# Value products of cross attention: both heads of a pair in one matmul, row sums from ScalarE's exponentials

**Profile.** One profiled execution on the slowest core, in us unless ns is written; L12 is line 12 of the kernel. 1 busy time (PEld: TensorE's weight loads), 2 busy tenths in 40 slices (PEclk: granted clock), 3 DMA queues, 4 the chain that ended last, 5 costly groups with the idle time before them and its releaser, 6 DMA issues.

```text
span 272.4 us, 7261 instructions
## 1 busy us (share of the span) xinstructions
PE 223.6 (82%) x2889; PEld 186.7 (69%) x2889; DVE 164.3 (60%) x344; ACT 131.2 (48%) x299; POOL 128.7 (47%) x98
## 2 busy tenths in 40 slices
PE   1599999999999396773992699995999998988660
PEld 1466768778887285762581589995999987876550
DVE  2764845868777132477687989553949646343512
ACT  1226756876775305463583145738876433323300
POOL 2767179985779993014000800898999200000000
PEclk9999999999999958996896589999899999999997
DMA  7818902244042244000004030058540000000002
GB/s 223 198 8 278 342 3 96 82 138 156 11 148 77 95 141 154 2 4 1 2 0 156 6 150 2 0 156 308 168 146 4 0 2 2 2 2 2 4 8 79
DMA packets 18168, 22.87 MB, mean 84 GB/s; under 512 B 3449, under 2 KB 15825, under 8 KB 18129
## 3 DMA queue, kind: packets, MB, share of 16 engines
q1 hardware_dynamic: 18130, 22.33, 25.1%
HBM read 21.79 MB, written 0.52 MB: 82 GB/s over the span
## 4 chain that ended last, share of the span: by engine, by line
PE 40%; POOL 23%; DVE 13%; issue 9%; ACT 7%; DMA 4%; SPq 2%; PEld 0%; PEldq 0%; DVEq 0%; ACTq 0%; POOLq 0%
PE ps L895 11%; POOL wp L490 10%; PE ps L912 9%; POOL stage L488 5%; POOL wp L486 3%; PE ps L759 3%; DMA brow<-in_L_ffn_b_dram 2%; DMA stage<-in_L_ffn_w_dram 2%; PE ps L860 2%; PE ps L647 2%; PE ps L938 2%; PE ps L636 2%; POOL hp L490 1%; DVE we L1482 1%; ACT wp L1006 1%
## 5 line engine op out<-in xcount | busy, mean ns | idle before, releaser
L490 POOL TENSOR_TENSOR wp<-stage,wp 128x2048 f16<-128x2048 f32 x13 | 54.9, 4222 | 1.1
L895 PE MATMUL ps<-xg,wp 128*128 128x128 f16 x576 | 42.3, 228 | 5.0 <-DVE hp L1462 2.7
L488 POOL TENSOR_SCALAR stage<-stage 128x2048 f32<-128x2048 f32 x14 | 28.3, 2019 | 31.2 <-ACT wp L1006 30.6
L895 PEld LDWEIGHTS ps<-xg,wp 128*128 128x128 f16 (+1 forms) x576 | 38.0, 102 | 7.2 <-issue 5.6
L1153 ACT ACTIVATE ps<-ps,biasT 128x128 f32<-128x128 f32 x96 | 26.6, 354 | 28.3 <-PE ps L895 28.3
L912 PE MATMUL ps<-wp,hp 128*128 128x256 f16 (+1 forms) x288 | 36.0, 272 | 3.2 <-issue 3.1
L1460 DVE CAST hp<-ps 128x512 f16<-128x512 f32 x24 | 16.5, 687 | 31.8 <-ACT ps L1153 31.8
L912 PEld LDWEIGHTS ps<-wp,hp 128*128 128x128 f16 x288 | 26.5, 97 | 6.9 <-issue 4.0
L1020 ACT ACTIVATE prob<-ps,nmax 128x256 f32<-128x256 f32 x64 | 25.1, 477 | 6.7 <-DVE nmax L1248 6.4
L1248 DVE TENSOR_REDUCE nmax<-ps 128x4 f32<-128x1024 f32 x16 | 19.5, 1222 | 11.3 <-PE ps L613 11.2
L1006 ACT ACTIVATE wp<-stage 128x2048 f16<-128x2048 f32 x10 | 18.9, 1917 | 6.8 <-DMA stage<-in_L_ffn_w_dram 6.8
(11 more groups left out here) (192 smaller groups left out, 418.1 us busy)
## 6 DMA issues: line engine op xcount, KB each, us to landing
stage<-in_L_ffn_w_dram SPq DMA_DIRECT2D x16, 1024.0 KB, 5.5
ctx_ring<-in_ctx_dram SPq DMA_DIRECT2D x4, 512.0 KB, 5.7
stage<-in_L_ffn_rw_dram SPq DMA_DIRECT2D x1, 1024.0 KB, 7.7
xs<-in_x_dram SPq DMA_DIRECT2D x1, 512.0 KB, 3.9
out_dram<-xn SPq DMA_DIRECT2D x4, 128.0 KB, 1.8
wraw<-in_L_xattn_q_w_dram SPq DMA_DIRECT2D x1, 256.0 KB, 4.2
wraw<-in_L_xattn_k_w_dram SPq DMA_DIRECT2D x1, 256.0 KB, 4.4
wraw<-in_L_xattn_v_w_dram SPq DMA_DIRECT2D x1, 256.0 KB, 5.9
```

The costliest lines, as they stand in the source:

```text
L488: pool.tensor_scalar(w, w, WSCALE, 1.0, ALU.mult, ALU.mult).then_inc(chunk_scaled, 1)
L490: pool.tensor_tensor(lo, w, hi, ALU.subtract).then_inc(split_lo_p, 1)
L895: m = pe.matmul(ps[:, 2 + half, i * P:(i + 1) * P], weights(expert(b), wl, dc * HID + hc * P, P), xg[:, b % 2, xl, dc, :], start=(n == 0), ...
```

**Starting point.**

| What | Value |
|---|---|
| time, median of 3 | 276.13 us (273.36 to 277.17) |
| the profiled execution's own time | 274.12 us |
| its span | 272.4 us |
| TensorE busy | 223.6 us (82%) |
| VectorE busy | 164.3 us (60%) |
| ScalarE busy | 131.2 us (48%) |
| GpSimd busy | 128.7 us (47%) |
| value products of cross attention | 512 matmuls, 50.1 to 99.8 us |
| chain that ended last | TensorE 40%, GpSimd 23%, VectorE 13%, issue 9% |

**Computes.**

```python
# cross attention; x is 8 x 64 x 256, ctx_1024 is 8 x 256 x 256
scores = jnp.einsum('bhqd,bhkd->bhqk', q, k) / jnp.sqrt(jnp.float32(HD))
scores = jnp.where(mask, -jnp.inf, scores)
probs = jax.nn.softmax(scores, axis=-1)
ctx = jnp.einsum('bhqk,bhkd->bhqd', probs, v)
...
x = x + cross_attention(layernorm(x), ctx_1024, mask)
x = x + self_attention(layernorm(x))
x = x + experts(layernorm(x))
```

**Patch.** The values lose their column of ones. One matmul now takes the whole turned piece (128 keys, 128 columns: two heads of 64 queries) as weights and the values of both heads (32 columns). Of its result (128 rows x 32 columns) the rows of one head are used in its own 16 columns; the other two quarters are products of one head's probabilities with the other's values and are left alone. The accumulators of the four exponentials of a unit write the row sums (`psum_x`). The results lie with the heads on the partitions, so the addition to the stream is four instructions of 64 partitions x 8 x 16, one for each batch element and head of a pair.

```diff
@@ layout
-        v_sb = asb("v_sb", [P, KT, XH, VW])
+        v_sb = asb("v_sb", [P, KT, D])
+        psum_x = asb("psum_x", [P, UNITS, 2, 2])
@@ gpsimd
-            link(pool.memset(v_sb[:, :, :, XD:VW], 1.0))
@@ tensor: times_values
                 if u % 4 == 0 and t >= 2:
-                    pe.wait_ge(x1_ready, t - 1)
+                    pe.wait_ge(x1_parts, 4 * (t - 1))
                 for i in range(2):
                     pe.wait_ge((pt_out_a, pt_out_d)[i], u + 1)
-                    for h2 in range(2):
-                        head = 8 * c + 2 * (2 * pp + i) + h2
+                    g = 4 * c + 2 * pp + i
+                    for j in range(2):
                         for kt in range(2):
-                            for j in range(2):
-                                m = pe.matmul(ps[SQ * j:SQ * (j + 1), 6 + t % 2, head * VW:(head + 1) * VW],
-                                              pT[:, u % 2, i, 2 * kt + j, SQ * h2:SQ * (h2 + 1)],
-                                              v_sb[:, 2 * (2 * t + j) + kt, head, :],
-                                              start=(kt == 0), stop=(kt == 1))
+                            m = pe.matmul(ps[:, 6 + t % 2, (8 * j + g) * PW:(8 * j + g + 1) * PW],
+                                          pT[:, u % 2, i, 2 * kt + j, :],
+                                          v_sb[:, 2 * (2 * t + j) + kt, g * PW:(g + 1) * PW],
+                                          start=(kt == 0), stop=(kt == 1))
                 m.then_inc(pv_done, 1)
@@ scalar: exps
                         m = act.activation(prob[:, u % 2, i, j * SK:(j + 1) * SK],
                                            ps[:, 2 * (u % 2) + i, j * SK:(j + 1) * SK],
-                                           ACT.Exp, bias=nmax[:, u, 2 * i + j:2 * i + j + 1])
+                                           ACT.Exp, bias=nmax[:, u, 2 * i + j:2 * i + j + 1],
+                                           accum_out=psum_x[:, u, i, j:j + 1])
@@ vector: add_cross
-                add_heads(ps[:, 6 + t % 2, 0:XH * VW].rearrange("p (h d) -> p h d", d=VW), orec[:, t, :], XD, 1, t,
-                          x1_ready)
+                dve.wait_ge(exp_ready, 2 * 4 * (t + 1))
+                link(dve.reciprocal(orec[:, t, :], psum_x[:, 4 * t:4 * t + 4].rearrange("p u i j -> p (u i j)")))
+                o = ps[:, 6 + t % 2, :].rearrange("p (j g d) -> p j g d", j=2, d=PW)
+                link(dve.tensor_tensor(o, o, orec[:, t, :].rearrange("p (g j) -> p j g", j=2).unsqueeze(3).broadcast_to(
+                    [P, 2, XH // 2, PW]), ALU.mult))
+                for j in range(2):
+                    for h2 in range(2):
+                        stream = xs[SQ * j:SQ * (j + 1), t, :].rearrange("p (g h d) -> p g h d", h=2, d=XD)[:, :, h2, :]
+                        dve.tensor_tensor(stream, o[SQ * h2:SQ * (h2 + 1), j, :, XD * h2:XD * (h2 + 1)], stream,
+                                          ALU.add).then_inc(x1_parts, 1)
+                dve.wait_ge(x1_parts, 4 * (t + 1))
+                norm_stats(1, t)
```

More of the change, by code:

```diff
@@ L66, in perceiver_layer @@
     SSCALE = DH ** -0.5
-    VW = XD + 1
+    PW = 2 * XD
     es = ExitStack()
@@ L176, in perceiver_layer @@
         KV_ONLY = 4 * (8 * NTOK + DC * D + 3 * DC * D + 3 * DC * P + 6 * DC * R + P + D) + 2 * (4 * DC * D + 2 * DC * NTOK)
-        LIVE = 2 * (2 * KT * XH * VW + B * SK + 4 * DC * NTOK + 2 * DC * B * SK)
-        LIVE += 4 * (4 * 2 * SK + 4 * 2 * P * 2 + 3 * DC * P + UNITS * 4 + NT * H * (DH + 1) + NT * XH)
+        LIVE = 2 * (2 * KT * D + B * SK + 4 * DC * NTOK + 2 * DC * B * SK)
+        LIVE += 4 * (4 * 2 * SK + 4 * 2 * P * 2 + 3 * DC * P + 2 * UNITS * 4 + NT * H * (DH + 1) + NT * XH)
         spacer = asb("spacer", [P, E * 8 * DC * HID - KV_ONLY - LIVE], U8)
-        v_sb = asb("v_sb", [P, KT, XH, VW])
+        v_sb = asb("v_sb", [P, KT, D])
+        psum_x = asb("psum_x", [P, UNITS, 2, 2])
         mask_row = asb("mask_row", [P, B * SK], BF16)
@@ L270, in perceiver_layer @@
         pv_done = sem("pv_done")
-        x1_ready = sem("x1_ready")
+        x1_parts = sem("x1_parts")
         x2t_done = sem("x2t_done")
@@ L356, in perceiver_layer @@
         QB, KB, SQB, SKB, RB, EB = 0, DC, 2 * DC, 3 * DC, 4 * DC, 4 * DC + HC
-        CONSTS = 20
+        CONSTS = 19
         @block.sync
@@ L697, in turn_x1 @@
                 pe.wait_ge(pt_out_d, UNITS)
-                pe.wait_ge(x1_ready, NT if t == 3 else t + 1)
+                pe.wait_ge(x1_parts, 4 * (NT if t == 3 else t + 1))
                 turn_tile(t).then_inc(x2t_done, 1)
@@ L738, in self_values @@
                 if t == 0:
-                    pe.wait_ge(consts, 12)
+                    pe.wait_ge(consts, 11)
                 for k in range(4):
@@ L1037, in _ @@
                     act.wait_ge(v_done, 2 * n + j + 1)
-                    if n == 0:
-                        act.wait_ge(consts, 11)
                     t = 4 * n + 2 * j
-                    act.copy(v_sb[:, t:t + 2, :, 0:XD],
-                             ps[:, 4 + j, :].rearrange("p (t h d) -> p t h d", t=2, d=XD)).then_inc(v_out, 1)
+                    act.copy(v_sb[:, t:t + 2, :], ps[:, 4 + j, :].rearrange("p (t d) -> p t d", t=2)).then_inc(v_out, 1)
                 if n == 0:
```

**Predicted.** TensorE was taken to pace cross attention, with the chain through that stage belonging to GpSimd. Gains of 3.1 + 1.7 = 4.8 us, less 0.5, gave 4.3 us off 275.6: 271.3 us, range 268.0 to 275.0.

**Effect.** Slower: a run takes 3.5% more time than it did.

| | before | changed |
|---|---|---|
| time, median of ten runs | 276.53 us (273.36 to 277.63) | 286.85 us (283.66 to 298.13) |
| ratio | | 1.0349, 95% interval 1.0289 to 1.041 |
| span of the profiled execution | 272.4 us | 286.8 us (its own time 288.57 us) |
| GpSimd's share of the chain of waits | 23% | 4% |

The kernel became 3.5% slower. The comparison leaves out disturbed runs, so the ratio and the medians differ slightly.

What follows compares the result with a forecast made beforehand.

Steps and rivals of the forecast that it cites:

- TensorE paces cross attention: Cross attention's sixteen units: TensorE busy all 12.00 us from 72 to 84 us, one unit taking 3.04 us.
- The change makes 8 products of 32, at 65 ns each, 0.52 us a unit: Value products on TensorE: 1.04 us a unit before at 33 ns each; period expected about 2.7 us, 0.35 less.
- Row sums cost ScalarE 0.1 us each and don't bind: Cross attention's exponentials: four row sums a unit take ScalarE from 2.1 to 2.5 us.
- The way named as the strongest to the other side: Row sums at 0.3 us each make ScalarE's unit 3.3 us, 0.26 longer than now; time 277 us.
- VectorE 0.2 us a unit more: Addition to the stream: four short ones replace one, about 0.2 us a unit on top of VectorE's 2.3.
- GpSimd's gaps of 6.2 us, in which it waits for VectorE, shrink by 3.1: GpSimd's queue of norms and weight splits: tile 1 ready 3.1 us earlier after nine units, so about 3.1 us of gaps go.
- The end of cross attention gives 1.7 us back: Last two units, behind GpSimd's last norm, at half clock: 64 value products in 3.53 us become 16 in 1.8.

**Why the prediction was wrong.**

It said 271.3 us with a gain from cheaper value products, and the kernel took 286.85 us against 276.53. The main cause of the slower time is that TensorE, which paces cross attention, takes 1.80 us for a unit's value products in the full-width form and 1.04 us in the old one. Ahead of the products it saves 0.09 us, and the period of a unit at full clock is 0.66 us longer. The first twelve of the 16 units took 8.15 us more in the profiled executions, and the last four, of which three ran at half clock, 2.9 us more. With only the products put back to half width, and all the rest of the change kept, the kernel took 278.2 us beside 276.12.

- *TensorE paces cross attention*: right, and it is why the error came through in full. It was busy 12.00 of 12 us before and after, and the period of a unit went from 3.04 to 3.70 us.
- *The change makes 8 products of 32, at 65 ns each, 0.52 us a unit*: this step failed, twice. The 32 were records, two for every float32 product of the code, so 16 records stay and not 8; that alone turns 0.52 us into 1.04, no gain at all. And the 65 ns was taken as twice 33 ns for twice the columns. But 33 ns was no cost of a record by itself: it was half of an overlapped pair. With the second head's products left out, 64-column records with no partner in the other half of the array started 58 ns apart, and a unit's 16 took 1.05 us, 66 ns each with the edges of the group. Two that took turns needed the same 1.05 us for 32 records. Full-width records started 112 ns apart, 1.80 us for 16. So the new form puts one record of 112 ns in the place of two that shared 58 ns. (112 - 58) ns x 16 = 0.86 us; the edges of the group, to the turning before it and the scores behind it, give 0.2 us of that back, and 0.66 us is the measured difference of the period.
- The Trainium skill's page "TensorEngine Tiling (Array Packing)", section "Key Properties", says that different tiles of the array can load weights and multiply in parallel; the runs agree, with 1.05 us for 16 records of one half and 1.05 us for 32 of both.
- The Trainium skill's page "TensorE: Matmul & The Clock Gate", section "LDWEIGHTS (loading the stationary operand)", puts a load at the number of columns divided by 1.2, in ns. From that page the estimate is 107 ns for 128 columns and 53 ns for 64. In the traces the starts of records of these widths lie 112 and 58 ns apart, 5 ns more each, and the measurement decides.
- *Row sums cost ScalarE 0.1 us each and don't bind*: right, though no row stood behind the 0.1. The step from one exponential to the next went from about 0.36 to 0.45 us; with the sums alone added, ScalarE was busy 9.69 of 12 us in place of 8.33, and the kernel took 277.76 us beside 276.72. The way named as the strongest to the other side, dear row sums, was not what happened.
- *VectorE 0.2 us a unit more*: near. The division over 512 elements and four additions took 1.1 us more for each tile of four units. With the half-width products put back this is likely the most of what remained, 2 us: TensorE's turning waited for VectorE once a tile there, 0.56 us in one such place, and with the row sums alone added it was busy without a break from 60 to 84 us.
- *GpSimd's gaps of 6.2 us, in which it waits for VectorE, shrink by 3.1*: the mechanism was right, and its sign was wrong because the period was. The four waits, 6.4 us before by their idle times in GpSimd's timeline, grew to 13.6 us, and GpSimd left the chain of waits (23% to 4%), as TensorE itself now came last.
- *The end of cross attention gives 1.7 us back*: 16 records of 110 ns were expected for the last two units; it was 32 of 208 ns, 6.67 us for 3.53 before. The lower clock was foreseen, and a third unit at that clock (3.25 us in the chain of waits, for 1.71 at full clock) wasn't.

**What to carry to other kernels.**

Before merging narrow products into a wide one, look at whether neighbours already run in different column halves of the array: a pair of narrow records then takes the time of one, and the wide form has to beat the pair. Take the cost of a form from a row of that same form, and count what the rows count, since a float32 product stood there twice. If narrow products are kept, let the halves take turns: eight in a row of one half cost 1.35 us for 1.04 here, and the kernel took 278.62 us beside 276.12.

**What the hardware showed that was not expected.**

The clock can fall while TensorE is never idle. With full-width products that streamed only 16 columns, the granted clock fell from 1.00 to 0.50 at about 54 us, although TensorE was busy 2.00 of 2 us in each window from 50 us on, and stayed at 0.50 to beyond 100 us; the kernel took 331.47 us. With 32 columns in the same place the clock was 1.00 until TensorE was idle at 98 us. From 48 to 50 us TensorE was busy 1.54 of 2 us in both kernels, so that stretch doesn't tell them apart. A full busy row is no sign that the clock is held; what made it fall stays open.

The second of the two halves is free and not only cheaper: 16 records of one half took 1.05 us, and 32 of both halves in turn took 1.05 us.

Eight records of one half followed by eight of the other still overlap in part: the next eight start with the fifth of the eight before them, and 32 records took 1.35 us.
